# Three subtractions moved from GpSimd to VectorE at the end of a top-2 expert stage

## What was changed

The three subtractions that make the lower halves of the k, v and q weights leave GpSimd's stream. They stand on VectorE behind the loop, ahead of the last addition, with the same operands and the same waits (both conditions are met early in the stage).

```diff
@@ gpsimd
-                def last():
-                    if att is not None:
-                        pool.wait_ge(s_wh, 5)
-                        pool.wait_ge(s_full, 4)
-                        for at, full in ((1, att.kv[:, 0]), (2, att.kv[:, 1]), (0, wq)):
-                            nc.gpsimd.tensor_tensor(att.w_split[:, at, 1], full, att.w_split[:, at, 0].bitcast(F32),
-                                                    ALU.subtract).then_inc(s_wl, 1)
-
-                steps(first, step, last, pool.Fori)
+                steps(first, step, lambda: None, pool.Fori)
@@ vector
+                def last():
+                    if att is not None:
+                        dve.wait_ge(s_wh, 5)
+                        dve.wait_ge(s_full, 4)
+                        for at, full in ((1, att.kv[:, 0]), (2, att.kv[:, 1]), (0, wq)):
+                            nc.vector.tensor_tensor(att.w_split[:, at, 1], full, att.w_split[:, at, 0].bitcast(F32),
+                                                    ALU.subtract).then_inc(s_wl, 1)
+                    add_out(B - 1, 1)
+
                 dve.sem_inc(s_x, 2)
-                steps(first, step, lambda: add_out(B - 1, 1), dve.Fori)
+                steps(first, step, last, dve.Fori)
```

## The computation

```python
x = x + 0.5 * _L1_ffn_ref(_layernorm(x), ...)   # first top-2 stage
x = x + _L1_attn_ref(_layernorm(x), ...)        # attention behind it

def _L1_ffn_ref(hidden_states, ...):
    ...
    combine = jnp.zeros((b, E)).at[jnp.arange(b)[:, None], top_i].set(top_w)
    for e in range(E):
        hmid = jax.nn.gelu(jnp.einsum('bth,hf->btf', hidden_states, w1[e]) + b1[e], approximate=False)
        y = jnp.einsum('btf,fh->bth', hmid, w2[e]) + b2[e]
        out = out + combine[:, e][:, None, None] * y

def _L1_attn_ref(x, w_kv_down, w_kv_up, w_q, w_out):
    kv = (x @ w_kv_down) @ w_kv_up
    k, v = kv[..., :HD], kv[..., HD:]
    q = x @ w_q
    ...
```

## Where the time went without the edit

| | |
|---|---|
| time, median of 3 runs | 2020.67 us (2020.53 to 2025.0) |
| profiled execution | 2022.84 us, span of the trace 2020.7 us, mean granted TensorE clock 0.978 |
| busy over the span | PE 93%, DVE 87%, ACT 72%, POOL 7% |
| 1199.0 to 1212.9 us, 13.9 us | PE 13.90, DVE 13.33, ACT 12.24, POOL 5.22 us busy, PEclk 1.00 |
| 1212.9 to 1229.3 us, 16.4 us | PE 11.94, DVE 16.14, ACT 7.42, POOL 10.59 us busy, PEclk 0.81 |
| 1229.3 to 1238.4 us, 9.1 us | PE 9.10, DVE 7.99, ACT 5.29, POOL 0.00 us busy, PEclk 0.97 |

### One profiled run, no edit

The page is one execution under the profiler, slowest core; times in us unless marked ns, Lnnn a source line. Parts: engine busy times, 40 slices in busy tenths (PEclk is TensorE's granted clock), DMA queues, the critical chain, the costliest instruction groups (busy, mean ns, idle before and its releaser), DMA issues. The chain is left out here.

```text
span 2020.7 us, 40902 instructions
## 1 busy us (share of the span) xinstructions
PE 1881.8 (93%) x13345; PEld 1477.1 (73%) x13345; DVE 1749.1 (87%) x5201; ACT 1453.5 (72%) x3817; POOL 149.7 (7%) x132
## 2 busy tenths in 40 slices
PE   4989889999999999979989796999999999999698
PEld 3877767777777777757878585677777777777477
DVE  6877699999999999967776797999999999999797
ACT  3547378888878888846564785788878888878597
POOL 0003210000000000000030332000000000000032
PEclk9999999999999999989999898999999999999899
DMA  2002100000000000000011230000000000000122
GB/s 70 1 1 62 52 19 4 12 6 7 12 7 6 12 4 9 1 22 1 0 56 40 84 84 27 9 4 12 9 4 12 7 6 12 7 6 1 43 84 84
DMA packets 68938, 45.50 MB, mean 23 GB/s; under 512 B 9280, under 2 KB 61584, under 8 KB 68752
## 3 DMA queue, kind: packets, MB, share of 16 engines
q1 hardware_dynamic: 68752, 43.15, 7.4%
HBM read 32.56 MB, written 2.10 MB: 17 GB/s over the span
## 5 line engine op out<-in xcount | busy, mean ns | idle before, releaser
L523 ACT ACTIVATE a_prob<-a_prob,a_neg_max 128x512 f32<-128x512 f32 (+3 forms) x1024 | 571.6, 562 | 220.2 <-DVE a_neg_max L617 220.2
L617 DVE CUSTOM_DVE_ANT_0 a_prob<-bank,a_rel 128x512 f32<-128x512 f32 (+3 forms) x1024 | 430.4, 486 | 0.1
L438 PE MATMUL bank<-ident,a_prob 128*128 128x128 f32 x2560 | 373.7, 277 | 10.6 <-ACT a_pt L528 4.6
L438 PEld LDWEIGHTS bank<-ident,a_prob 128*128 128x128 f32 x2560 | 290.2, 141 | 95.5 <-ACT a_pt L528 38.5
L646 DVE TENSOR_SCALAR a_prob<-a_prob,a_inv 128x512 f32<-128x512 f32 (+3 forms) x1024 | 314.8, 382 | 4.5
L455 PE MATMUL bank<-a_pt,a_v 128*64 128x512 f32 (+3 forms) x2048 | 304.0, 439 | 0.0
L455 PEld LDWEIGHTS bank<-a_pt,a_v 128*64 128x64 f32 x2048 | 135.9, 137 | 152.6 <-issue 119.1
L528 ACT COPY a_pt<-bank 128x512 f32<-128x512 f32 x384 | 218.4, 569 | 4.0 <-PE bank L438 4.0
L523 ACT ACTIVATION_READ_ACCUMULATOR a_prob<-a_prob,a_neg_max 128x1 f32 x1024 | 198.1, 193 | 0.0
L399 PE MATMUL bank<-a_k_pair,a_q_pair 64*128 64x512 f32 (+3 forms) x1024 | 181.7, 347 | 4.2 <-DVE a_k_pair L633 4.2
L624 DVE COPY a_pt<-bank 128x512 f32<-128x512 f32 x256 | 175.1, 684 | 5.7 <-PE bank L438 5.7
(11 more groups left out here) (301 smaller groups left out, 3731.4 us busy)
## 6 DMA issues: line engine op xcount, KB each, us to landing
t_w<-in_L_ffn_w SPq DMA_DIRECT2D x64, 256.0 KB, 3.3
early<-in_L_ffn_w SPq DMA_DIRECT2D x32, 256.0 KB, 3.0
a_xt_seq<-pair_hi SPq DMA_DIRECT2D x64, 64.0 KB, 1.8
a_xt_seq<-pair_lo SPq DMA_DIRECT2D x64, 64.0 KB, 1.9
x_tokens<-in_L_attn_x SPq DMA_DIRECT2D x4, 512.0 KB, 6.9
out<-x_tokens SPq DMA_DIRECT2D x8, 256.0 KB, 2.4
early<-in_L_attn_w_qkv SPq DMA_DIRECT2D x2, 512.0 KB, 4.6
a_wo<-in_L_attn_w_out SPq DMA_DIRECT2D x2, 512.0 KB, 4.5
```

The lines of the kernel that those rows point to most:

```text
L438: ins = pe.transpose(turn_to[c][:, col:col + P], prob[:, ring, u, src:src + P], ident[:])
L523: nc.scalar.activation(tile, tile, ACT.Exp, bias=neg_max[:, ring, o:o + 1], scale=-1.0, accum_out=total[:, ring, o:o + 1]).then_inc(s_e, 1)
L617: nc.vector.tensor_tensor_reduce(out=prob[:, ring, u, at:at + size], in0=score_at(u, i), in1=rel[:, T - size:T], scale=-slope, scalar=-MAS ...
```

## Forecast, written ahead of the run

VectorE was taken to set the pace at the end of the stage. Its chain changes by -6.0 + 1.2 = -4.8 us, of which the next stage could take 0.3 back, giving 2016.1 us, range 2014.2 to 2018.5 us.

## On the chip

About level: a run takes 0.16% less time than it did.

The kernel after took 2018.95 us (median of 20 runs, 2016.25 to 2023.42), the kernel before 2023.05 us (median of 20, 2018.6 to 2025.63). The ratio is 0.9984, 95% interval 0.9978 to 0.9990. A second comparison with 10 more runs of after gave 0.9984 again (0.9974 to 0.9994). So about 3.2 us came off (2.0 to 4.5 by the interval; the two medians lie 4.1 us apart). Single runs of one kernel spread over 7 us. The measured 2018.95 us lies 0.45 us above the range that was forecast, 2014.2 to 2018.5.

A forecast was written before the change was run, and what follows sets the result against it.

The forecast's parts named there:

- VectorE held up by GpSimd: End of the stage: GpSimd's subtractions stretch VectorE's weight and bias work from 1.57 to 7.54 us; moving them saves about 6.0 us.
- its waits and its low clock: TensorE beside GpSimd's subtractions: it loses its waits and lowered clock there, so it shouldn't become the limit; no size given.
- The delay on VectorE: Ahead of the stage's last addition: three added subtractions take likelier 3.55 us, less a 2.38 us hole, so about 1.2 us later.
- this shift: End of the stage: TensorE may finish up to 1.5 us earlier against VectorE, making the hole smaller; the sum stays -4.8 us.
- The sum in the stage: VectorE's chain to the end of the stage: -6.0 + 1.2 = -4.8 us.
- From the stage to the whole kernel: Behind the stage: some start costs of the next stage could take 0.3 us back.
- The level: Whole kernel before the change: 2020.67 us, the median of three runs, on which the predicted 2016.1 us stood.

## Review

### Why the prediction was right in the stage and wrong in the whole time

**VectorE held up by GpSimd: right.** The prediction read the long VectorE instructions, 7.54 us for work that takes 1.57, as GpSimd holding VectorE up on the shared memory, and put 6.0 us on it. In the kernel after, the same instructions took 1.55 us and the stretch from the fifth to the seventh of the stage's eight additions fell from 27.55 to 21.61 us, so by 5.94 (5.86 in a second pair of traces). This is the main cause of the measured gain. TensorE did lose its waits and its low clock: in the kernel before it had waits of 0.36, 2.08 and 2.02 us there and a granted clock of 0.81, in the kernel after one wait of 0.19 us and a clock of 1.00 (1211.7 to 1221.3 us). VectorE's chain had one gap of 0.15 us, where the prediction saw none.

With GpSimd's subtractions of the kernel before done twice, four remainders of hidden values grew from 2.49 to 8.98 us; with them kept on GpSimd but started behind the seventh addition, the same stretch took 21.49 us. So it is the overlap in time that costs, not the work itself. The lines show what is held: the scaled copy of 512 columns, which takes 0.48 us alone, and instructions that read two tensors from on-chip memory, each until about the end of a GpSimd subtraction. Statistics (1.00 us) and the addition whose second operand is a TensorE result (0.69 us) ran beside GpSimd at their usual length when its subtractions started late.

The Trainium skill, "SBUF — State Buffer", section "SBUF: two separate sides", says that GpSimd and VectorE share a pair of ports which one of them gets for a whole instruction while the other fully blocks, where VectorE's instruction is in one of its two-port modes or has two inputs in on-chip memory while GpSimd reads there. No run shows whether the scaled copy is in such a mode. By that rule VectorE gets about one instruction in between two subtractions, and the trace of before agrees: in 8.1 us beside the three subtractions three long instructions ended, of 2.61, 2.75 and 2.07 us. The second and third of them:

```profile
1219.02 2.75 DVE L1967 SCALAR_TENSOR_TENSOR t_w_lo<-t_w,t_mix,t_w_hi 128x512 fp32r<-128x512 f32 x1
1221.93 2.07 DVE L1979 SCALAR_TENSOR_TENSOR t_b_mix<-t_bias,t_mix,t_b_mix 128x1 f32<-128x1 f32 x1
```

**The delay on VectorE: right.** The prediction gave the three subtractions 3.55 us, less a hole of 2.38 us in which VectorE waited, so 1.2 us more than before on VectorE's chain. They took 3.50 us, and from the seventh addition to the next stage's first VectorE instruction there were 7.84 us in place of 6.84, so 1.0 more. This is the delay against the kernel before, and less than what the subtractions cost. TensorE, freed from its waits, is done earlier against VectorE: with the subtractions left out the last addition waited only 1.58 us, and the stage ended 2.0 us earlier than in the kernel after. So they still cost 2.0 us there. The prediction named this shift (up to 1.5 us; it was 0.8) and rightly left it out of its sum.

**The sum in the stage: right.** -5.94 + 1.00 = -4.94 us in one pair of traces, -4.83 in a second, against -4.8.

**From the stage to the whole kernel: wrong.** The prediction let all but 0.2 to 0.3 us of that reach the end. The whole time gave 3.2 us (2.0 to 4.5). This step failed: on average some 1.7 us (4.9 - 3.2, so 0.4 to 2.9) did not reach the end. Two traces of each kernel show such a loss behind the attention, a larger one: from the attention's last statistics to the last addition of the kernel 127.3 and 126.9 us before, 130.1 and 130.3 after, the mean 3.1 us more, and the attention itself unchanged within 0.6 us. In the first 20 us of this, TensorE behind the same waits of 2.58 and 0.37 us ran at its full clock before (eight matmuls in 1.06 us) but went on at the lower of its two levels for some 3 us after (the same eight in 1.92 us), which cost 1.6 us. With four more subtractions on VectorE, which let the stage end as late as before, this part went back to 18.8 us and the whole kernel to a ratio of 1.0003 (0.9992 to 1.0014). So the loss there isn't a cost of the moved instructions; it goes with when the attention's end is reached. The other 1.5 us are a second fall of the clock, early in the last stage: twelve matmuls took 3.0 us in both traces of before, at a granted clock of 1.00, and 4.5 us in both of after, most of them at 0.50. With four more subtractions on VectorE this part did not go back: the twelve took 4.5 us, and the last stage 109.4 us, between 108.3 before and 109.8 after. Whether the clock falls there doesn't go with the time alone, and what decides it stays open.

**The level: too low.** This is the second step that failed. The predicted 2016.1 us stood on 2020.67 us, the median of three runs. Over 20 runs the kernel before has 2023.05 us, with single runs from 2018.6 to 2025.6. The three runs' level was low by 2.4 us, and this alone carries the time out of the range: from 2023.05 the 4.57 us that were forecast lead to 2018.48, just inside it. The loss behind the attention alone would not have done it: 2020.67 less 3.2 is 2017.5. The change itself, 0.16% faster, lies within 0.3%, to which a chance of 0.84 was given.

### What to carry to other kernels

When VectorE sets the pace, look at what GpSimd does in the same microseconds: compare an instruction's length with that of its twin when GpSimd is idle, and count the difference on VectorE's chain, not GpSimd's own busy time. Moving such work onto VectorE costs its length less the wait that remains on VectorE once the other engines are freed too, which may be shorter than the wait in the trace of before. For a few microseconds in two thousand, take the level of the kernel before from many runs, and expect that stages behind the change can give back a part of the gain through TensorE's clock (here 1.7 of 4.9 us by the ratio of the times, 3.1 us in the traces).

The kernel after still has such places. Beside GpSimd's last split of first-layer weights (1212.11 to 1214.54 us) two remainders of hidden values took 1.10 and 1.79 us, where the median one takes 0.69. No run shows what moving that split would give.

### What the runs showed of the hardware that was not expected

- The same matmuls ran at TensorE's full clock in some traces and partly at its lower level in others, at two places. At the attention's end 64 matmuls were busy for 8.4 us in four traces and for 9.7 to 10.0 in the four others, with 18.8 against 19.7 to 20.4 us. Early in the last stage twelve matmuls took 3.0 us in three traces and 4.5 in five, and the wait ahead of them doesn't tell which: it was 1.99 us in one trace of either kind.
- The mean granted clock of a stretch doesn't tell the cost. The trace with GpSimd's subtractions doubled shows 0.87 at the attention's end and still 18.8 us: the clock was 1.00 there while TensorE worked, and fell to 0.50 about when the last of these matmuls ran.
- GpSimd is slowed by the overlap as well: a subtraction of 128x1024 took 2.34 to 2.36 us beside VectorE instructions that it doesn't hold, and 2.6 to 2.9 us beside those that it does.
